# A mixture-of-experts layer on one core: the gates stored in the token rows, one gather per slot, and another order of gathers and scatters on GpSimd

**Profile.** One profiled execution on the slowest core, in us unless ns is written; L12 is line 12 of the kernel. 1 busy time (PEld: TensorE's weight loads), 2 busy tenths in 40 slices (PEclk: granted clock), 3 DMA queues, 4 the chain that ended last, 5 costly groups with the idle time before them and its releaser, 6 DMA issues.

```text
span 455.9 us, 15610 instructions
## 1 busy us (share of the span) xinstructions
PE 407.9 (89%) x5084; PEld 369.8 (81%) x5085; DVE 302.9 (66%) x775; ACT 256.1 (56%) x564; POOL 262.5 (58%) x338
## 2 busy tenths in 40 slices
PE   2878899999999998894999999998999998999990
PEld 2356687777779887884999999997999997999990
DVE  2798888888868985661666766665767667444450
ACT  3633554445866445562667676666667675454540
POOL 6876754555465244637675676575575577555551
PEclk9999999999999999997999999999999999999996
DMA  7998262010442415252534543553543521121221
GB/s 242 368 339 326 65 226 82 34 46 24 161 125 111 98 60 164 36 161 44 163 75 133 161 123 86 161 135 74 161 123 84 161 35 35 27 30 35 35 26 21
DMA packets 28161, 52.36 MB, mean 115 GB/s; under 512 B 6806, under 2 KB 15382, under 8 KB 28092
## 3 DMA queue, kind: packets, MB, share of 16 engines
q1 hardware_dynamic: 18940, 38.56, 26.2%
q0 software_dynamic: 9200, 13.53, 14.9%
HBM read 45.32 MB, written 8.98 MB: 119 GB/s over the span
## 4 chain that ended last, share of the span: by engine, by line
PE 51%; DVE 15%; issue 11%; DMA 10%; POOL 6%; ACT 2%; DVEq 1%; SPq 1%; ACTq 1%; POOLq 0%
PE bank L1663 32%; PE bank L1683 15%; DVE area_n L1045 2%; DMA rows_of<-c_rows,idx_next 2%; DMA w_lo<-in_mlp_rows 2%; DMA out<-area_n,scatter_i 2%; POOL rstd L452 2%; DMA out<-area_n,idx_now 2%; PE bank L1578 1%; PE bank L1617 1%; ACT area_n L705 1%; DVE w_hi L1080 1%; DVE stats L1055 1%; DVE area_h L1358 1%; DVE area_n L1049 1%
## 5 line engine op out<-in xcount | busy, mean ns | idle before, releaser
L1663 PE MATMUL bank<-area_h,w_hi 128*128 128x128 f16 x2240 | 192.6, 220 | 6.3 <-DVE w_lo L1118 3.2
L1663 PEld LDWEIGHTS bank<-area_h,w_hi 128*128 128x128 f16 x2240 | 149.9, 98 | 10.1 <-issue 8.0
L1663 PE MATMUL bank<-area_h,w_lo 128*128 128x128 f16 x1120 | 154.8, 220 | 0.0
L1358 DVE SCALAR_TENSOR_TENSOR area_h<-bank,area_h 128x256 f32<-128x256 f32 x140 | 59.3, 424 | 95.5 <-PE bank L1663 76.6
L1683 PE MATMUL bank<-w_hi,area_h 128*128 128x256 f16 x560 | 98.8, 274 | 1.1 <-DVE area_h L1363 1.1
L1663 PEld LDWEIGHTS bank<-area_h,w_lo 128*128 128x128 f16 x1120 | 86.3, 98 | 0.0
L853 ACT ACTIVATE area_h<-bank 128x256 f32<-128x256 f32 x140 | 53.5, 382 | 58.0 <-PE bank L1663 47.9
L1683 PE MATMUL bank<-w_lo,area_h 128*128 128x256 f16 x280 | 76.7, 274 | 0.0
L860 ACT ACTIVATE area_h<-area_h 128x256 f16<-128x256 f32 x140 | 58.0, 415 | 18.4 <-DVE area_h L1358 17.4
L1118 DVE SCALAR_TENSOR_TENSOR w_lo<-staged,w_hi (+1 forms) x64 | 59.9, 970 | 8.4 <-ACT w_hi L748 7.3
L651 POOL DMA_INDIRECT out<-area_n,idx_now x29 | 49.6, 1710 | 25.2 <-POOL area_n L645 16.3
(11 more groups left out here) (226 smaller groups left out, 612.8 us busy)
## 6 DMA issues: line engine op xcount, KB each, us to landing
staged<-in_moe_w SPq DMA_DIRECT2D x64, 384.0 KB
c_rows<-w_lo SPq DMA_DIRECT2D x8, 256.0 KB, 2.2
area_h<-in_x SPq DMA_DIRECT2D x1, 1536.0 KB, 13.8
area_x<-in_x_cols SPq DMA_DIRECT2D x5, 256.0 KB, 2.6
w_hi<-in_mlp_w SPq DMA_DIRECT2D x1, 768.0 KB
w_lo<-in_int_w SPq DMA_DIRECT2D x1, 768.0 KB, 11.6
area_x<-in_x_cols SPq DMA_DIRECT2D x1, 768.0 KB, 14.3
w_hi<-in_id_rows SPq DMA_DIRECT2D x1, 576.0 KB, 16.4
```

The costliest lines, as they stand in the source:

```text
L1358: v.scalar_tensor_tensor(hidden[:, q, :], ps_up[q], H_SCALE / W_SCALE, silu_g[:, q, :], ALU.mult, ALU.mult).then_inc(hidden_done, 1)
L1663: last = mm(ps[:, f * P:(f + 1) * P], part[:, col:col + P], x_t[:, xp * KC + k, :], start=(i == 0), stop=(i == 3 * KC - 1))
```

**Timings so far.**

- median of 3 runs: 461.25 us (459.03 to 462.21)
- the profiled execution: 457.83 us, span 455.9 us
- granted TensorE clock, mean: 0.984
- TensorE busy: 407.9 us, 89% of the span
- VectorE busy: 302.9 us, 66%
- GpSimd busy: 262.5 us, 58%
- ScalarE busy: 256.1 us, 56%

**Computes.**

```python
logits = einsum('bth,eh->bte', c, router_w) + router_b
topv, topi = top_k(logits, 2)
gates = softmax(topv, axis=-1)
for e in range(8):
    w = sum(gates * (topi == e), axis=-1)
    h = silu(c @ gate_w[e].T) * (c @ up_w[e].T)
    acc = acc + (h @ down_w[e].T) * w[..., None]
out = x + acc
```

**Change tried.** A stored row grows from 256 to 264 words: its last eight words are the token's eight gates (zero for experts that were not chosen). One gather per slot brings both; VectorE multiplies the eight gates by the one-hot vector of the slot's expert, adds them up, and signals `gate_seen`, for which the next gather waits. The gate words are zeroed early and stored once the gates are made; the table of gates remains for the early slots, whose rows are gathered before there are gates. The index for the second gather, the second gather itself and GpSimd's copy of its result go. On GpSimd the gathers of slots 8 to 10 are put ahead of the scatters 4 to 6 (four ahead); from then on the order is the loop's (three ahead).

```diff
-        c_dram = nc.dram_tensor("c_rows", [T, 2 * D], F16, kind="Internal").ap()
-        gate_dram = nc.dram_tensor("gate_rows", [T * E, 1], F32, kind="Internal").ap()
+        row_dram = nc.dram_tensor("c_rows", [T, D + E], I32, kind="Internal").ap()
+        c_dram = row_dram[:, 0:D]
+        gate_dram = nc.dram_tensor("gate_rows", [T, E], F32, kind="Internal").ap()
...
+        rows_raw = sb("rows_raw", [P, EARLY, D + E], I32)
+        rows_of = rows_raw[:, :, 0:D].bitcast(F16)
+        row_gates = rows_raw[:, 0, D:].bitcast(F32)
...
                 if g == 3:
+                    sp.wait_ge(no_gates_ready, 1)
+                    sp.dma_start(row_dram[:, D:].rearrange("(t p) e -> p t e", p=P), place[:].bitcast(I32)).then_inc(zeros_in, 16)
...
             sp.wait_ge(gate_table_ready, 1)
-            sp.dma_start(gate_dram.rearrange("(t p e) o -> p t (e o)", p=P, e=E), place[:]).then_inc(gates_stored, 16)
+            sp.dma_start(gate_dram.rearrange("(t p) e -> p t e", p=P), place[:]).then_inc(gates_stored, 16)
+            sp.wait_ge(zeros_in, 16)
+            for s in range(EARLY):
+                sp.wait_ge(first_gather[s], 16)
+            sp.dma_start(row_dram[:, D:].rearrange("(t p) e -> p t e", p=P), place[:].bitcast(I32)).then_inc(gates_stored, 16)
...
             def gather_slot(s):
 
-                pool.tensor_copy(idx_next[:], gather_i[:, ds(s, 1), :].rearrange("p a i -> p (a i)")).then_inc(next_copied, 1)
+                pool.tensor_copy(idx_next[:], gather_i[:, ds(s, 1)]).then_inc(next_copied, 1)
                 pool.wait_ge(next_copied, s - (EARLY - 1))
                 pool.wait_ge(xt_done, s)
+                pool.wait_ge(gate_seen, s)
                 pool.sem_inc(pool_held, 1)
-                pool.indirect_dma_start(rows_of[:, 0, :], None, c_dram,
-                                        bass.IndirectOffsetOnAxis(ap=idx_next[:, 0:1], axis=0)).then_inc(next_gather, 16)
-                gather_gate(gate_next[:], idx_next[:, 1:2], slot_gate_in)
...
+                pool.indirect_dma_start(rows_raw[:, 0, :], None, row_dram,
+                                        bass.IndirectOffsetOnAxis(ap=idx_next[:], axis=0)).then_inc(next_gather, 16)
...
             def gathered(s):
                 pool.wait_ge(next_gather, s * 16 - 16 * (EARLY - 1))
                 pool.sem_inc(slot_x_ready, 1)
-                pool.wait_ge(slot_gate_in, s * 16 - 16 * (EARLY - 1))
-                pool.tensor_copy(slot_gate[:, ds(s, 1)], gate_next[:]).then_inc(slot_gate_ready, 1)
...
             scatter_early(3)
-            pool.wait_ge(scattered, 16 * EARLY)
-            pool.sem_inc(ring_free, 1)
-            scatter(EARLY)
-            with pool.Fori(EARLY + 1, ahead) as s:
+            for s in range(EARLY, EARLY + 3):
+                gather_slot(s + 4)
+                if s == EARLY:
+                    pool.wait_ge(scattered, 16 * EARLY)
+                    pool.sem_inc(ring_free, 1)
+                scatter(s)
+                gathered(s + 4)
+            scatter(EARLY + 3)
+            with pool.Fori(EARLY + 4, ahead) as s:
                 gather_slot(s + 3)
                 scatter(s)
                 gathered(s + 3)
...
                 v.tensor_tensor(x_t[:, KC:2 * KC], x_full[:], x_t[:, 0:KC], ALU.subtract).then_inc(xt_ready, 1)
+                if not isinstance(s, int) or s >= EARLY:
+                    v.tensor_tensor(gate_pick[:], row_gates, expert_hot[:, ds(s, 1), :].rearrange("p a e -> p (a e)"),
+                                    ALU.mult).then_inc(gate_picked, 1)
+                    dve.wait_ge(gate_picked, s - (EARLY - 1))
+                    v.tensor_reduce(slot_gate[:, ds(s, 1)], gate_pick[:], AX.X, ALU.add).then_inc(gate_seen, 1)
...
             def gather_index():
                 dve.wait_ge(slots_done, 1)
-                link(v.tensor_scalar(gather_f[:], ps_token, -1.0, 0.0, ALU.add, ALU.max))
-                beside(v.tensor_copy(gather_i[:, :, 0], gather_f[:]))
-                v.scalar_tensor_tensor(gather_i[:, :, 1], gather_f[:], float(E), expert[:, 0:NS], ALU.mult, ALU.add)\
-                    .then_inc(gather_ready, 1)
-                dve.wait_ge(route, steps)
+                v.tensor_scalar(gather_i[:], ps_token, -1.0, 0.0, ALU.add, ALU.max).then_inc(gather_ready, 1)
+                link(v.tensor_tensor(expert_hot, iota[:, None, 0:E].to_broadcast([P, NS, E]),
+                                     expert[:, 0:NS, None].to_broadcast([P, NS, E]), ALU.is_equal))
```

More of the change, by code:

```diff
@@ L119, in moe_program @@
         slot_cmp = area_x[:, 0:4 * D]
-        rows_of = sb("rows_of", [P, EARLY, 2 * D], F16)
+        rows_raw = sb("rows_raw", [P, EARLY, D + E], I32)
+        rows_of = rows_raw[:, :, 0:D].bitcast(F16)
+        row_gates = rows_raw[:, 0, D:].bitcast(F32)
+        early_gates = sb("early_gates", [P, EARLY, E], F32)
+        gate_pick = sb("gate_pick", [P, E], F32)
+        expert_hot = area_x[:, 12 * D:12 * D + NS * E].rearrange("p (s e) -> p s e", s=NS)
         x_full = sb("x_full", [P, KC, P], F32)
@@ L208, in moe_program @@
         early_gather = sb("early_gather", [P, EARLY], I32)
-        early_gate_at = sb("early_gate_at", [P, EARLY], I32)
         expert_pad = sb("expert_pad", [P, 1], F32)
@@ L214, in moe_program @@
         ENDS, AHEAD = NS, NS + 1 + E
-        gather_f = sb("gather_f", [P, NS], F32)
-        gather_i = sb("gather_i", [P, NS, 2], I32)
+        gather_i = sb("gather_i", [P, NS], I32)
         scatter_i = sb("scatter_i", [P, NS], I32)
@@ L234, in moe_program @@
         table_f = spare_lo[0:ROWS, 8 * D:9 * D]
-        idx_now, idx_end, idx_next = sb("idx_now", [P, 1], I32), sb("idx_end", [P, 2], I32), sb("idx_next", [P, 2], I32)
-        gate_next = sb("gate_next", [P, 1], F32)
+        idx_now, idx_end, idx_next = sb("idx_now", [P, 1], I32), sb("idx_end", [P, 2], I32), sb("idx_next", [P, 1], I32)
         bank = [ctx.enter_context(nc.psum_tensor(f"bank{i}", [P, 512], F32)) for i in range(8)]
@@ L312, in moe_program @@
         gate_table_ready, gates_stored, slot_gate_in = sem("gate_table_ready"), sem("gates_stored"), sem("slot_gate_in")
-        slot_gate_ready, early_gate_in = sem("slot_gate_ready"), sem("early_gate_in")
+        gate_seen, early_gate_in, gate_picked = sem("gate_seen"), sem("early_gate_in"), sem("gate_picked")
+        zeros_in, no_gates_ready = sem("zeros_in"), sem("no_gates_ready")
         gather_ready, ctl_ready, out_ready = sem("gather_ready"), sem("ctl_ready"), sem("out_ready")
@@ L406, in store_c @@
                              .rearrange("a p j d -> p (a j) d"),
-                             c_parts[:, ds(g & 1, 1)].rearrange("p a j k d -> p (a j) (k d)")).then_inc(c_stored, 16)
+                             c_parts[:, ds(g & 1, 1)].rearrange("p a j k d -> p (a j) (k d)").bitcast(I32)).then_inc(c_stored, 16)
                 sp.wait_ge(c_stored, g * 16 + 16)
@@ L502, in _ @@
             const(pool.memset(ones_e[:], 1.0))
+            const(pool.memset(place[:], 0.0))
             const(pool.memset(bias_sb[:, 3:6, :, :], 0.0))
@@ L515, in _ @@
             pool.tensor_copy(ident16[:], ident[:]).then_inc(consts_ready, 1)
+            pool.sem_inc(no_gates_ready, 1)
             def input_low(g, n):
@@ L532, in gather_early @@
                 for s in slots:
-                    pool.indirect_dma_start(rows_of[:, s, :], None, c_dram[0:ET * P, :],
+                    pool.indirect_dma_start(rows_raw[:, s, :], None, row_dram[0:ET * P, :],
                                             bass.IndirectOffsetOnAxis(ap=early_gather[:, s:s + 1], axis=0))\
@@ L545, in group @@
                 if isinstance(g, int) and g == NG - 1:
-                    pool.wait_ge(early_index_ready, 2)
+                    pool.wait_ge(early_index_ready, 1)
+                    pool.wait_ge(zeros_in, 16)
                     pool.wait_ge(c_stored, 16 * EG)
@@ L605, in gather_slot, with gather_gates @@
             def gather_slot(s):
-                pool.tensor_copy(idx_next[:], gather_i[:, ds(s, 1), :].rearrange("p a i -> p (a i)")).then_inc(next_copied, 1)
+                pool.tensor_copy(idx_next[:], gather_i[:, ds(s, 1)]).then_inc(next_copied, 1)
                 pool.wait_ge(next_copied, s - (EARLY - 1))
                 pool.wait_ge(xt_done, s)
+                pool.wait_ge(gate_seen, s)
                 pool.sem_inc(pool_held, 1)
-                pool.indirect_dma_start(rows_of[:, 0, :], None, c_dram,
-                                        bass.IndirectOffsetOnAxis(ap=idx_next[:, 0:1], axis=0)).then_inc(next_gather, 16)
-                gather_gate(gate_next[:], idx_next[:, 1:2], slot_gate_in)
-            def gather_gate(dst, index, landed):
-                pool.indirect_dma_start(dst, None, gate_dram, bass.IndirectOffsetOnAxis(ap=index, axis=0))\
-                    .then_inc(landed, 16)
+                pool.indirect_dma_start(rows_raw[:, 0, :], None, row_dram,
```

(22 more changed lines are left out.)

**After the run.** The edit cost 3.2% of the run time.

The changed kernel takes 474.94 us (median of 4 runs, 472.71 to 476.44) against 461.13 us before (with a fourth run of that kernel): 1.0325 times as long, 95% interval 1.0277 to 1.0374. The ratios and intervals of this document are computed from fast runs alone and differ a little from the quotient of two medians.

What follows compares the result with a forecast made beforehand. The prediction took TensorE to bound the steady slots, with the change acting where it waits for gathered rows. Sum: 461.25 - 9.5 (gain) + 3 (charge) = about 454.8 us, range 448 to 463.

Steps and rivals of the forecast that it cites:

- with the longer VectorE work and the extra stores I charge 3 us: Cost side of the sum: 3 us for possible stalls in slots with weight traffic, longer VectorE work and extra stores.
- the change acts where TensorE is not the bound: Premise: TensorE bounds the steady slots; the change acts elsewhere, where TensorE waits 8.5 us for gathered rows.
- the gain of 9.5 us: Gain side, range 8 to 11 us: 5 to 7 of stall, 2.9 of clock, about 1 of smaller waits.
- the stall before slot 8: TensorE's 7.1 us wait for slot 8's gathered rows, forecast to shrink to 0 to 2 us, gaining 5 to 7.
- the clock lost with it: After slot 8's stall the granted clock is 0.59 over 7 us; regaining it was put at 2.9 us.
- the smaller waits: TensorE's waits for gathered row tiles other than slot 8's stall, expected to give about 1 us.
- No clock loss: Claim that with 0 to 2 us of stall remaining, the clock would not drop, gaining 2.9 us.
- The strongest way to the other side: GpSimd's loop exceeds the slot: 0.6 us in some 28 slots, 17 against 9 gained; slower by over 1%: 0.14.

**Why the prediction was wrong.**

It forecast 454.8 us, with a range of 448 to 463, and the kernel takes 474.94 us against 461.13.

**The main cause.** The two operations that pick a slot's gate stand on VectorE between the split of the gathered rows and the split of a later expert's weights, behind which the slot's first product of gate and up waits. That product ended only 0.13 us before TensorE's third quarter needed it (202.77 and 202.90 us in slot 7 of the kernel before). The pick made the way to it longer by 0.63 us, and most slots that split weights went from 8.20 to 8.78 us. Added alone to the kernel before, with its result unused, the pick took the time from 460.49 to 470.41 us; taken out of the changed kernel alone, it brought 474.94 down to 463.65 us; moved to another place in VectorE's order, 460.37 us.

**The step that failed: "with the longer VectorE work and the extra stores I charge 3 us".** This term was mis-sized; the pick alone measured 9.9 us where it was added and 11.3 us where it was taken out. The prediction held that the change acts where TensorE is not the bound, and looked only at what the pick does to the gather. It did not ask what VectorE does next, and who waits for that. The rows of the kernel before could have shown it: split of the rows at 199.37, weight split at 200.17, the slot's first product at 202.35 to 202.77, the matmuls that need it at 202.90. VectorE was 66% busy over the kernel and had 0.13 us of slack in this line.

**The second term that failed: the gain of 9.5 us.** It was to come from the stall before slot 8, the clock lost with it and the smaller waits. With the pick taken out, the changed kernel should have shown it; it took 463.65 us against 460.49, so no gain. From slot 0's to slot 12's transposition that kernel took 115.42 us against 116.36 before: about 1 us was left. This miss is as large as the first: 8 of the 20 us between forecast and measurement are the pick's (11.3 - 3), about 8.5 are the missing gain (9.5 - 0.9), and about 4 are at the end of the kernel (below). These come from different kernels and executions, so they add up only roughly.

**Why the gain did not come: the stall moved from slot 8 to slot 11.** The forecast was that the 7.1 us stall before slot 8 would shrink to 0 to 2 us, without a loss of clock. In the changed kernel it did vanish: slot 8's transposition began 75.94 us after slot 0's instead of 81.55. But where the order written out ahead of the loop goes over into the loop's, two scatters stand with no gather between them, and slot 11 waited 5.28 us, with a granted clock of 0.53 and then 0.75 around it. With the order alone put into the kernel before, 2.05 us were left at slot 8, 5.17 us stood before slot 11, and the time was 460.14 against 460.49 us. "No clock loss" was wrong for the same reason: the prediction followed the gathers only to slot 8 and not to the end of the new order.

**Why 0.32 us of work cost 0.63.** The pick puts the start of the last operation before the weight split 0.64 us later (262.83 to 263.47). From there the weight split begins 0.79 us on (263.47 to 264.26), in the kernel before 0.80 us (199.37 to 200.17), though the one operation lasts 0.16 us and the other 0.42. In that stretch VectorE's sequencer works through nine register and branch instructions: the condition, the loop over the weight pieces and the addresses of the split. In the changed kernel, 263.40 to 264.28 us (count, duration in ns as least, median, greatest, then first and last start):

```profile
L1385 DVEq ALU_OP  x2: 45/45/45, 263.5 to 263.6; - x2
L1385 DVEq COMPARE_BRANCH  x1: 50/50/50, 263.6 to 263.6; - x1
L1386 DVEq MOVE  x1: 36/36/36, 263.7 to 263.7; - x1
L1386 DVEq FUSED_REGOPS  x1: 51/51/51, 263.8 to 263.8; - x1
L1134 DVEq ALU_OP  x2: 40/40/40, 263.9 to 264.1; - x2
L1134 DVEq FUSED_REGOPS  x2: 57/66/75, 264.0 to 264.1; - x2
```

They begin 0.02 us after the start of the last operation, and the split begins 0.05 us after the last of them. At each of the 23 entries of this loop the distance is 0.79 to 0.85 us in either kernel; one weight split ahead of the loop's first entry stands outside it, with a single such instruction before it, and starts 0.34 us (before) and 0.08 us (after) behind the start of the last operation. So the entry of the loop runs beside the operation ahead of it and takes the same time whether that one is long or short; what counts is how much later that operation starts. The Trainium skill, in "Perfetto Trace Analysis", section "Sequencer Loop", says that engine instructions are pushed into a queue while control instructions are executed by the sequencer itself; the trace agrees, with nine control instructions running beside and behind the operation ahead of them. The profile names ScalarE's split of the same weights as the releaser, but that begins 0.44 us ahead of VectorE's split of the rows in both kernels (198.93 and 262.39), so it was no later than before while VectorE followed it after 1.87 us instead of 1.24.

**The strongest way to the other side had nearly the size, by coincidence, and not the mechanism.** It said that the line of pick, gather, scatter and announcement on GpSimd might exceed the slot, 0.6 us in each of 28 slots, ending near 469 us. The loss per slot was about that, but with the pick gone and the gather still waiting for the end of VectorE's slot, slots were back at 8.20 us in most places, and from slot 12 to slot 27 it took 127.11 us against 126.35 before. GpSimd's 110 us of waiting for the pick were idle time that hardly anyone paid for, and the loss ended where no more weights were split: from slot 29's to slot 33's transposition each slot took 8.20 us with the pick in place.

**What the prediction left out.** At the end of the kernel scatters are what is waited for, and there the gather's wait does cost: from slot 35's transposition to the last scatter 8.28 us instead of 6.30; with the pick moved ahead, 6.22. Another 2 us lie between the last scatter and the end (11.3 against 9.3 us). The last scatter's data are in place early in that stretch, and most of the rest is one instruction that closes GpSimd's program; before, then after:

```profile
L67 POOLq DRAIN  x1: 5181/5181/5181, 450.5 to 450.5; - x1
```

```profile
L67 POOLq DRAIN  x1: 7100/7100/7100, 466.2 to 466.2; - x1
```

It lasts 7.10 us in all three kernels with the longer rows and one gather per slot, and 5.18 us in the three with the old rows and two gathers. Which of the two sets it, and what it waits for, stays open. Without the pick the changed kernel is 1.0076 times as long as the one before (interval 1.0046 to 1.0106), about 3 us: roughly these two losses of 4 us, less the 1 us gained up to slot 12.

**What to carry to other kernels.**

Before adding an operation to an engine, however small, look at what comes behind it in that engine's order and which engine waits for that: its mean busy share says nothing, the distance from its last result to the moment the next engine needs it does. An operation costs least where its engine waits anyway, here ahead of the last product of a slot (460.37 us) instead of before the weight split (474.94 us). And when a short prologue order hands over to a loop with another distance, follow the chain past the hand-over: a stall that is removed ahead of it may stand again behind it.

**What the runs showed of the hardware that was not expected.**

- Two VectorE operations of 128 x 8 with a semaphore between them were busy 0.32 us and moved the work behind them by 0.63 us: at the head of the loop that follows, nine register and branch instructions run on VectorE's sequencer from the start of the last operation on, and the loop's first operation began 0.79 us after that start when the last operation lasted 0.16 us, and 0.80 us when it lasted 0.42.
- The indirect gathers, now started while VectorE splits weights, were busy on GpSimd for 1.5 us each there (1.53 at 264.60, beside the two weight splits that began at 264.26) against 1.0 us where no weights are split (1.04 at 441.87); the mean went from 1,031 to 1,376 ns. "Perfetto Trace Analysis" of the Trainium skill, section "Optimizing Scalar/DVE Operations", says that GpSimd and VectorE share a read port of the on-chip memory, which the trace agrees with but does not single out as the reason.
- The DRAIN that closes GpSimd's program lasted 5.18 us in the three kernels with 256-word rows and two gathers per slot, and 7.10 us in the three with 264-word rows and one; it lies between the last scatter and the end, so its 1.92 us are in the measured time.
